# TensorE's program of a recurrent stage: a loop of four steps, or all 64 steps written out

**Profiler page.** One profiled execution on the slowest core, in us unless ns is written; L12 is line 12 of the kernel. 1 busy time (PEld: TensorE's weight loads), 2 busy tenths in 40 slices (PEclk: granted clock), 3 DMA queues, 4 the chain that ended last, 5 costly groups with the idle time before them and its releaser, 6 DMA issues.

```text
span 2070.5 us, 67160 instructions
## 1 busy us (share of the span) xinstructions
PE 1752.0 (85%) x28601; PEld 868.1 (42%) x28602; DVE 1549.1 (75%) x2552; ACT 1210.2 (58%) x1220; POOL 868.5 (42%) x538
## 2 busy tenths in 40 slices
PE   3999999999999999999999999999999993333333
PEld 2555454545454545454545545455555541000000
DVE  3688787878787878777877878788888876566666
ACT  3466565555565556555564656566666654665666
POOL 4555454545454545555555545455555541000000
PEclk9999999999999999999999999999999995555555
DMA  7244444444444444444343444445333225999999
GB/s 169 84 125 124 124 124 124 124 125 124 124 121 107 120 123 120 125 123 125 111 131 100 130 118 124 124 124 135 84 84 84 54 87 180 402 261 386 418 422 249
DMA packets 100620, 318.11 MB, mean 154 GB/s; under 512 B 11584, under 2 KB 45376, under 8 KB 87040
## 3 DMA queue, kind: packets, MB, share of 16 engines
q1 hardware_dynamic: 100352, 313.90, 51.6%
HBM read 191.69 MB, written 122.16 MB: 152 GB/s over the span
## 4 chain that ended last, share of the span: by engine, by line
PE 80%; DMA 9%; SPq 4%; issue 4%; DVE 2%; ACT 1%; POOL 0%; DVEq 0%; ACTq 0%; POOLq 0%
PE conv L487 74%; DMA MK<-mask_dram 8%; PE sums L511 3%; SPq L430 2%; PE conv L572 1%; PE stat L500 1%; SPq L416 1%; SPq L424 1%; DMA XA<-in_x 1%; DVE Y L986 0%; DVE F L986 0%; DMA MB<-mask_dram 0%; DVE S L986 0%; ACT F L680 0%; ACT S L690 0%
## 5 line engine op out<-in xcount | busy, mean ns | idle before, releaser
L487 PE MATMUL conv<-XH,wst 64*64 64x496 f16 (+3 forms) x18432 | 1069.9, 381 | 3.1 <-DVE wst L916 2.6
L487 PEld LDWEIGHTS conv<-XH,wst 64*64 64x64 f16 x18432 | 538.8, 108 | 519.5 <-issue 73.0
L732 POOL TENSOR_TENSOR X<-X,H 128x1024 f32<-128x1024 f32 x128 | 360.9, 2819 | 655.4 <-DVE H L843 655.4
L487 PE MATMUL conv<-XL,wst 64*64 64x496 f16 (+3 forms) x9216 | 546.2, 378 | 0.1
L607 ACT ACTIVATE F<-conv,both 128x1024 f32<-128x1024 f32 x128 | 154.1, 1204 | 379.1 <-PE conv L487 379.1
L487 PEld LDWEIGHTS conv<-XL,wst 64*64 64x64 f16 x9216 | 265.6, 107 | 220.2 <-issue 1.8
L617 ACT ACTIVATE S<-conv,both 128x1024 f32<-128x1024 f32 x128 | 154.1, 1204 | 312.0 <-PE conv L487 307.2
L572 PE MATMUL conv<-MK,spread 128*128 128x512 bf16 x255 | 120.4, 626 | 201.2 <-DVE MK L975 200.6
L859 DVE SCALAR_TENSOR_TENSOR Y<-MB,Y 128x1024 f32<-128x1024 bf16 x128 | 285.9, 2268 | 1.1 <-DMA MB<-mask_dram 1.1
L723 POOL TENSOR_TENSOR XL<-XN,XH 128x1024 f16<-128x1024 f32 x128 | 261.1, 2065 | 14.9 <-ACT XH L599 14.9
L739 POOL TENSOR_TENSOR pw<-ve,power 128x4 f32<-128x4 f32 x67 | 131.2, 1958 | 174.2 <-DVE ve L827 174.2
(11 more groups left out here) (110 smaller groups left out, 1336.2 us busy)
## 6 DMA issues: line engine op xcount, KB each, us to landing
X<-in_x SPq DMA_DIRECT2D x128, 512.0 KB, 6.6
x_dram<-X SPq DMA_DIRECT2D x52, 1024.0 KB, 5.4
X<-x_dram SPq DMA_DIRECT2D x46, 1024.0 KB, 9.4
XA<-in_x SPq DMA_DIRECT2D x128, 256.0 KB, 7.6
MB<-mask_dram SPq DMA_DIRECT2D x128, 256.0 KB, 4.1
out_dram<-Y SPq DMA_DIRECT2D x64, 512.0 KB, 7.0
out_dram<-F SPq DMA_DIRECT2D x32, 512.0 KB, 7.0
out_dram<-S SPq DMA_DIRECT2D x32, 512.0 KB, 7.1
```

Of the source, the lines that this page charges most:

```text
L487: last = mm(square(to)[:, top:bottom, left:right], wst[rows_of(from_half), TAPS * wpart + tap, outs], source.rearrange("p (a b) -> p a b", ...
L732: nc.gpsimd.tensor_tensor(at, at, pixels(H, h), ALU.add).then_inc(s["x1_ready"], 1)
```

**Old kernel.**

| | us |
|---|---|
| median of 3 runs | 2060.43 (2056.56 to 2063.56) |
| the profiled execution's own time | 2072.32 |
| its span in the profile | 2070.5 |
| PE (TensorE matmuls) busy | 1752.0 (85%) |
| DVE (VectorE) busy | 1549.1 (75%) |
| ACT (ScalarE) busy | 1210.2 (58%) |
| POOL (GpSimd) busy | 868.5 (42%) |
| DMA, mean over the span | 154 GB/s |

**Task.**

```python
def _L0_conv_ref(x, conv_w, conv_b, h0):
    y = conv(x, conv_w, 3x3, padding 1) + conv_b[None, :, None, None]
    f_gate, i_gate, h_tilde = jnp.split(y.reshape(B, T, 3 * HID, HT, WD), 3, axis=2)
    diff = f_gate - i_gate
    log_f = jax.nn.log_sigmoid(diff)
    log_i = log_f - diff
    log_values = jnp.concatenate([log_g(h0[:, None]), log_i + log_g(h_tilde)], axis=1)
    a_star = jnp.pad(jnp.cumsum(log_f, axis=1), ...)
    return jnp.exp(a_star + jax.lax.cumlogsumexp(log_values - a_star, axis=1))[:, 1:]

def _L1_conv_ref(x):
    m = x.sum(axis=1) != 0
    # mean and variance of each channel over the pixels of m, shorter images padded with pixel (0, 0)
    return jnp.where(m[:, None, :, :], x / jnp.sqrt(var + EPS), x)   # and the padded pixel (0, 0)

x = x + _L0_conv_ref(_gn(x), conv_w, conv_b, h0)
x = x + _L1_conv_ref(_gn(x))
```

**Change tried.** TensorE's program of the recurrent stage loses its loop: the steps 0 to 65 are all written out in Python's order, so every wait of TensorE in them compares with a constant, and the two counting registers and the helper that waited on them go. The matmuls, their order and their semaphores are the same. The programs of the other engines keep their loops, and so does the second stage on all engines.

```diff
-            f_due, hid_due = pe.alloc_register("f_due"), pe.alloc_register("hid_due")
-
-            def wait_due(semaphore, due, g, known):
-
-                if g.i is None:
-                    wait(pe, semaphore, known)
-                else:
-                    pe.wait_ge(semaphore, due)
-                    pe.reg_add(due, due, 1)
-
...
                 channel_sums(g + -2)
                 if g.exists():
                     wait(pe, s["xl_ready"], g.value(TILES, TILES))
-                    wait_due(s["f_done"], f_due, g, g.value(2, 0))
+                    wait(pe, s["f_done"], g.value(2, 0))
                 unit(g, 0, 0)
                 if g.exists():
-                    wait_due(s["hid_done"], hid_due, g, g.value(2, -1))
+                    wait(pe, s["hid_done"], g.value(2, -1))
                 unit(g, 1, 0)
                 if g.exists():
-                    wait_due(s["f_done"], f_due, g, g.value(2, 1))
+                    wait(pe, s["f_done"], g.value(2, 1))
                 unit(g, 0, 1, between=average)
                 if g.exists():
-                    wait_due(s["hid_done"], hid_due, g, g.value(2, 0))
+                    wait(pe, s["hid_done"], g.value(2, 0))
                 unit(g, 1, 1)
...
             pe.wait_ge(s["weights_laid"], 1)
-            for n in range(4):
-                step(At(None, n))
-            pe.reg_mov(f_due, 2 * 4)
-            pe.reg_mov(hid_due, 2 * 4 - 1)
-            with pe.Fori(0, (LOOP_END - 4) // 4) as i:
-                for q in range(4):
-                    step(At(i, 4 + q))
-            for n in range(LOOP_END, GROUPS + 2):
+            for n in range(GROUPS + 2):
                 step(At(None, n))
```

**Effect.** Change in run time: -2.6%.

| | before | after |
|---|---|---|
| median, us | 2061.99 (4 runs, 2056.56 to 2065.2) | 2009.89 (4 runs, 2002.98 to 2010.93) |
| ratio, 95% interval | | 0.9736 (0.9708 to 0.9763) |
| span of the profiled execution, us | 2070.5 | 2001.2 |
| end of the last convolution, from the span's start, us | 1703.62 | 1639.20 |
| from there to the end (second stage), us | 366.9 | 362.0 |

The kernel got faster by 2.6%; by the ratio, 54 us (49 to 60). In the two profiled executions 64.4 of 69.3 us went out of the recurrent stage, 4.9 out of the second stage, whose program is the same.

What follows compares the result with a forecast made beforehand. TensorE was taken to set the pace through the recurrent stage, with all the removed work on the path. 11 x (4.27 + 2.47) = 74 us off 2060.4 gave 1986 us, range 1972 to 2010.

Steps and rivals of the forecast that it cites:

- the unexplained idle time: TensorE's "issue" stops ahead of the channel sums in the recurrent loop: 11 stops, 47.0 us, 4.27 us each, read as the jumps'.
- a jump costs more than its stop: Recurrent loop: work just behind each stop is slower, 2.47 us more per jump beside 4.27 us of stop.
- the clock is the reason: Recurrent stage: granted clock said to fit the slower work, 0.98 over the looped stretch, 1.00 over the written-out one.
- the other engines' jumps: Other engines keep their loops; their jumps, hidden under TensorE's, could hold it about 1 us each time, some 11 us.
- a busier DMA: x1's stores make DMA busier in the looped stretch, 0.45 against 0.41 where written-out code ran; some gain may come back.
- the written-out code would keep TensorE busy: Written-out groups at the recurrent stage's end show what remains: PE busy 199.93 of 200 us at clock 1.00.
- straight code arriving too late beside the stores of x1: Strongest way to slower: TensorE stops every second of 48 groups, 162 us in place of 74, ending at 2148 us; slower 0.04.
- add code to be fetched: Recurrent stage: the change removes jumps, register waits and their additions, and adds nothing but code to be fetched.

**Why the prediction was right, and one term too large.**

The main cause: each jump back of TensorE's loop made the engine, which sets the pace, stop until the code at the loop's head had been fetched, and behind nearly every stop it worked at half clock for a few us. The 11 stops took 47.0 us of the trace before, and TensorE's busy time fell by another 17.0 us (1752.0 to 1735.0) once they were gone: 64.0 us, against 64.4 us by which the recurrent stage ended earlier.

**That the unexplained idle time was the jumps' was right.** It had been read from a count: 11 idle stretches, and 12 iterations with 11 jumps. With two steps in the loop's body instead of four there were 23 stops and 66 us more by the medians (2126.45 against 2060.13 us), 56 us by the ratio; with 24 steps and one jump there was one stop and 2010.45 us, as fast as written out to within the spread of the runs. That kernel keeps every register wait, so the constant waits are no part of the gain that can be seen: its trace leaves about 1 us for them.

**That a fetch lies behind it was not in the prediction's sum; the runs show it.** In the trace before, each of the 11 stops ends 1.7 to 1.8 us after one 16 KB packet of the instruction queue has landed; the stop from 550.39 to 555.18 us has its packet from 552.06 to 553.41. With the jump announced at the top of each iteration, and the jump and the register waits kept, the stops at the jump fell from 47.0 us to 0.2 and the kernel took 2023.24 us. And with a loop of 32 rounds that only adds to a register, put at each of the 11 places in the written-out program (341 jumps to code that had just run), the kernel took 2143.78 us: 0.32 us of stop a round, the round's register work included, and not one packet more on the instruction queue (222). The looped kernels moved 226, 246 and 270 packets with 2, 12 and 24 iterations: two more than the written-out program for each iteration, of 16 KB (0.39 MB for the 24 of 12 iterations); with the jump announced, 12 iterations moved 236. The Trainium skill (Runtime: NRT & Kernel Launch, Instruction fetch mechanics) says that code is refilled in blocks of 16 KiB, and that a taken branch whose target isn't in the current window waits for a DMA fetch of it; the packets, the far and the near jumps agree.

**That a jump costs more than its stop was right, its size was not.** The prediction took 2.47 us for the slower work behind a stop, from one jump, that at 550 us, and put it eleven times. Over all eleven it was 17.0 / 11 = 1.55 us; the one that was read lost 7.26 us in all, the second dearest of the eleven (3.9 to 7.7). With the mean the sum is 11 x (4.27 + 1.55) = 64 us in place of 74. That the clock is the reason was right too: the granted clock was 1.00 ahead of that stop and 0.50 in the 3.5 us behind it, the lower level, 1.2 GHz instead of 2.4. It falls behind a stop without a fetch as well: the register loops stopped TensorE 10.3 us a place, and behind one of these stops the clock was 0.50 too. Behind one stop of the kernel before, from 446.01 to 448.92 us, it stayed at 1.00, and that jump was the cheapest: beside its two stops of 2.91 and 0.54 us it lost 0.46 us.

**The rest of the gap, 10 to 14 us, is not settled.** 64 us off 2060 would give 1996 us, and the medians were 2009.89 and, in a second comparison, 2006.27 us. By the ratios the gain was 54 us (49 to 60) and 62 us (49 to 74). Two things can hide the difference. One is the second stage: two traces of the same new kernel end the recurrent stage at 1639.20 and 1639.38 us, but then take 362.0 and 375.7 us for the second stage, where VectorE's waits for the mask's loads came to 102.9 and 116.6 us. The other is the execution that the prediction read its terms from: it took 2072.32 us, 12 us more than the median that the sum starts from. With a recurrent stage as long as in that trace (1703.62 us) and the 1.8 us by which a time exceeds its span, the kernel before would need a second stage of 357 us for its median of 2061.99 us; the eight traces of all the kernels have 362.0 to 375.7. That points to a recurrent stage that usually loses less to the jumps than the traced one did; no trace of a faster execution of the kernel before is there to show it.

That 2009.89 us still lies in the forecast range, by 0.1 us, owes something to luck: what the forecast named as able to take gain back, the other engines' jumps (some 11 us) and a busier DMA, took none in the traces.

**That the written-out code would keep TensorE busy was right,** and the two ways to lose the gain again did not come: straight code arriving too late beside the stores of x1, and jumps of the other engines' loops holding TensorE. It was busy 600.00 of 600 us from 280 to 880 us, at clock 1.00, beside DMA at 0.48. The other engines' loops, put at about 1 us each time without a row for it, held it for nothing: from the first channel sums to the end of the stage the list of its waits has 0.3 us. And writing out did not add code to be fetched, as the prediction had it, but took some away: 222 packets for 246.

The stops of the loop of four steps came in two lengths, three of 2.9 to 3.0 us and eight of 4.7 to 4.9. The trace shows where they differ: in the eight the packet that ends the stop starts 1.5 to 1.8 us into it, in the three at most 0.1 us into it or up to 0.6 us ahead. Why it starts late stays open. The loads of x, which filled the DMA engines at all eleven, don't make the stops: with the jump moved to where the DMA engines carried little but code, a jump still cost 4.44 us, in two stops with eight matmuls between them, and the kernel took 2082.13 us. Each of those two stops has a packet of its own, so they are two fetches one after the other; that the second begins where the code crosses into the next block is argued and not shown.

**What to carry to other kernels.**

Where an engine that sets the pace runs a loop, count its idle stretches without a releaser against the loop's jumps back; if they agree, fewer jumps (a longer body) can give nearly all that writing out does: here one jump instead of eleven brought the kernel to 2010.45 us. Take the cost of an event from all its instances in the trace rather than from one, as the stop and the slower work behind it vary from jump to jump, and check whether the traced execution is as fast as the usual one. Where the loop must stay, announcing the jump ahead of time took away the stop at it, and most of the loss.

**What the runs showed of the hardware.**

- A body of two steps is fetched again in every iteration, as one of four is: 48 packets more than written out in 24 iterations.
- Where in the code the loop's head lies changes how a jump stops TensorE: one stop of 2.9 to 4.9 us at the start of a step, or two of 1.6 to 2.7 us three quarters through it. With the jump announced, the stop at it is gone and a later one is left, 1.0 to 1.9 us behind eight of the eleven jumps.
- From the landing of the code's packet to TensorE's next matmul the stops at the jumps took 1.7 to 1.8 us in the kernel before, and 1.7 to 2.0 us with two steps in the body.
- The clock does not always fall at once, or at all: behind a stop of 2.9 us the sums ran at clock 1.00, and the convolutions from 345.3 to 349.0 us at 0.54 (the windows below); behind another, from 446.01 to 448.92 us, the clock was 1.00 throughout.

```profile
341.30:344.10 2.80, 0.00 (x0) 0.00 (x0) 0.12 (x3) 2.71 (x3) 0.00 (x0) 1.00 1.01 238
344.20:345.20 1.00, 1.00 (x12) 0.16 (x14) 0.00 (x0) 1.00 (x2) 0.00 (x0) 1.00 1.03 201
345.30:349.00 3.70, 3.70 (x40) 1.64 (x39) 3.54 (x5) 2.36 (x5) 0.00 (x0) 0.54 0.66 147
```
